# Recommendation kernel: field-by-field indices within each half block, and a regrouped last block

**Profile.** How to read it: one execution, slowest core, us unless ns; L and a number is a source line. 1 busy time by engine, 2 the same in 40 slices (tenths; PEclk the granted TensorE clock), 3 DMA queues, 4 the chain that set the end, 5 groups by cost and what they waited for, 6 DMA issues and landing times.

```text
span 519.6 us, 10527 instructions
## 1 busy us (share of the span) xinstructions
PE 369.9 (71%) x1888; PEld 305.5 (59%) x1888; DVE 280.9 (54%) x1126; ACT 88.0 (17%) x367; POOL 378.2 (73%) x406
## 2 busy tenths in 40 slices
PE   3657877768875767866678776677867677776775
PEld 1446756557754656855567665466756566665553
DVE  5156444566364566454666545465545566454852
ACT  1111121111211112021121202111121111211132
POOL 6777777777777777777777777777777777777750
PEclk9975756767596776776767777677766777777875
DMA  4222222222222222222222222222222222222110
GB/s 115 55 53 58 55 57 57 54 60 53 57 55 54 58 53 57 55 53 59 52 57 55 53 58 53 58 53 54 58 53 58 53 53 58 55 58 55 52 45 3
DMA packets 19842, 28.71 MB, mean 55 GB/s; under 512 B 10959, under 2 KB 13264, under 8 KB 19793
## 3 DMA queue, kind: packets, MB, share of 16 engines
q0 software_dynamic: 12800, 26.24, 19.4%
q1 hardware_dynamic: 4246, 1.67, 1.4%
q10 hardware_dynamic: 2760, 0.46, 0.5%
HBM read 28.31 MB, written 0.01 MB: 55 GB/s over the span
## 4 chain that ended last, share of the span: by engine, by line
POOL 52%; issue 21%; PE 15%; DMA 8%; ACTq 2%; ACT 1%; DVE 1%; POOLq 0%
POOL gathered L275 52%; DMA gathered<-in_emb,rows 8%; PE p_wide L573 8%; PE top_bank L628 2%; PE t_bank L558 2%; PE p_wide L612 1%; ACTq L340 1%; PE top_bank L655 1%; ACT vecs L295 1%; PE bottom_bank L642 1%; ACT dots L310 1%; ACTq L333 0%; ACTq L325 0%; PE t_bank L597 0%; POOLq L82 0%
## 5 line engine op out<-in xcount | busy, mean ns | idle before, releaser
L275 POOL DMA_INDIRECT gathered<-in_emb,rows x400 | 377.5, 944 | 123.9 <-issue 117.9
L469 DVE COPY dots<-p_wide 26x56 f32<-26x56 f32 x988 | 241.3, 244 | 213.3 <-PE p_wide L573 200.2
L573 PE MATMUL p_wide<-vecs 128*128 128x104 f32 x992 | 189.0, 369 | 11.9 <-ACT vecs L295 10.3
L558 PE MATMUL t_bank<-ident,gathered 128*128 128x128 f32 x389 | 108.8, 355 | 124.4 <-DMA gathered<-in_emb,rows 112.0
L573 PEld LDWEIGHTS p_wide<-vecs 128*128 128x128 f32 x992 | 177.4, 277 | 24.9 <-issue 20.9
L558 PEld LDWEIGHTS t_bank<-ident,gathered 128*128 128x128 f32 x389 | 60.4, 170 | 163.9 <-DMA gathered<-in_emb,rows 137.5
L295 ACT COPY vecs<-t_bank 128x494 f32<-128x494 f32 (+5 forms) x329 | 77.0, 299 | 382.8 <-PE t_bank L558 280.6
L628 PE MATMUL top_bank<-dots,tw_pair 128*128 128x128 f32 x210 | 37.1, 349 | 0.0
L628 PEld LDWEIGHTS top_bank<-dots,tw_pair 128*128 128x128 f32 x210 | 36.5, 269 | 0.0
L531 PE MATMUL bottom_bank<-first_sb 13*128 (+1 forms) x64 | 11.8, 306 | 4.1 <-DMA first_sb<-in_first 4.1
L531 PEld LDWEIGHTS bottom_bank<-first_sb 13*128 13x128 f32 x64 | 8.7, 193 | 6.6 <-DMA first_sb<-in_first 4.1
(11 more groups left out here) (37 smaller groups left out, 55.1 us busy)
## 6 DMA issues: line engine op xcount, KB each, us to landing
direct<-in_emb SPq DMA_DIRECT2D x1172, 0.5 KB
direct<-in_emb ACTq DMA_DIRECT2D x876, 0.5 KB
gathered<-in_emb,rows POOLq DMA_INDIRECT x400, 3.0
tw_pair<-in_pair_weights SPq DMA_DIRECT2D x1, 448.0 KB, 4.5
square_sb<-in_square SPq DMA_DIRECT2D x1, 227.5 KB, 3.0
index_sb<-in_index SPq DMA_DIRECT2D x1, 195.0 KB, 3.1
direct_at<-direct_byte SPq DMA_DIRECT2D x9, 0.5 KB, 3.6
first_sb<-in_first SPq DMA_DIRECT2D x1, 117.0 KB
```

Of the source, the lines that this page charges most:

```text
L275: nc.gpsimd.indirect_dma_start(gathered[:, par, k, :], None, table, bass.IndirectOffsetOnAxis(rows[:, b * GATHERS + k:b * GATHERS + k + 1] ...
L469: last = nc.vector.tensor_copy(to, at)
L558: last = nc.tensor.transpose(t_bank[c % 2][:, (k - k0) * P:(k - k0 + 1) * P], at, ident[:])
L573: last = nc.tensor.matmul(p_wide[m][:, cols:cols + QUADS * FIELDS], four.rearrange("p j f -> p (j f)"), four[:, :, 1:VECS], start=True, st ...
```

**Starting point.**

| what | value |
|---|---|
| time, median of 3 runs | 519.32 us (518.44 to 520.48) |
| the profiled execution's own time | 521.52 us |
| its span | 519.6 us |
| busy: PE / PEld / DVE / ACT / POOL | 369.9 / 305.5 / 280.9 / 88.0 / 378.2 us |
| chain that ended last, by engine | POOL 52%, issue 21%, PE 15%, DMA 8% |
| GpSimd's idle time before gathers | 117.9 us "issue", 4.0 us for L558, 2.1 us for the row numbers |
| granted TensorE clock | 0.728 mean; 0.50 to 0.51 from 500 us on |

**Reference program.**

```python
h = jax.nn.relu(dense_x @ bw1 + bb1)                    # 13 -> 256
x_bottom = jax.nn.relu(h @ bw2 + bb2)                   # 256 -> 128
sparse_embs = emb_tables[field_idx, sparse_x]           # (B, 26, 128)
combined = jnp.concatenate([x_bottom[:, None, :], sparse_embs], axis=1)
interactions = jnp.einsum('bfd,bgd->bfg', combined, combined)
x_int = interactions[:, rows, cols]                     # upper triangle, 351 values
x_final = jnp.concatenate([x_bottom, x_int], axis=-1)
t = jax.nn.relu(x_final @ tw1 + tb1)                    # -> 128
t = jax.nn.relu(t @ tw2 + tb2)                          # -> 64
return jax.nn.sigmoid(t @ tw3 + tb3)                    # -> 1
```

**Modification.** In blocks 0 to 30 the indices of each half block (32 samples) are laid out field by field: 32 samples of field 0, then 32 of field 1, and so on. The copy of a chunk is then one rectangle, or two where the chunk crosses from one half to the other, read from PSUM with a stride of 32 elements. The last block keeps its order sample by sample, and so has a second set of row offsets, with a `table_rows` call of its own. In the last block the tile that single-row DMAs fetch is tile 9 instead of tile 12, and its chunks are six, of 4, 3, 3, 1, 1 and 1 tiles. The order of the products, of the previous pair's layers 2 and 3, of its ReLU and sigmoid, and of the last pair's dense layer is changed with them.

```diff
-    t_last = [(0, 4), (4, 7), (GATHERS - 1, GATHERS), (7, 9), (9, 10), (10, 11), (11, 12)]
+    t_last = [(0, 4), (4, 7), (7, 10), (10, 11), (11, 12), (12, 13)]
     p_last = [(0, 8), (8, 12), (12, 16)]
+    def field_parts(k0, k1):
+        for h in range(2):
+            lo, hi = max(P * k0, HALF * FIELDS * h), min(P * k1, HALF * FIELDS * (h + 1))
+            if lo < hi:
+                yield lo - P * k0, hi - P * k0, HALF * h, lo // HALF - FIELDS * h, hi // HALF - FIELDS * h
...
 # GpSimd
-            pool.wait_ge(s_rows, 6)
+            pool.wait_ge(s_rows, 7)
...
-                fetched = (DIRECT, LAST) if i == PAIRS - 1 else (DIRECT,)
+                fetched = (DIRECT, END_TILE) if i == PAIRS - 1 else (DIRECT,)     # END_TILE = 9
...
 # ScalarE
-            def vectors(b, par, c, chunks=t_chunks):
+            def vectors(b, par, c):
                 act.wait_ge(s_trans, NT * b + c + 1)
-                for row, s, ns, f, w in segments(*chunks[c]):
-                    last = nc.scalar.copy(vecs[:, par, s:s + ns, 1 + f:1 + f + w],
+                for lo, hi, s, f0, f1 in field_parts(*t_chunks[c]):
+                    last = nc.scalar.copy(vecs[:, par, s:s + HALF, 1 + f0:1 + f1],
+                                          t_bank[c % 2][:, lo:hi].rearrange("p (f s) -> p s f", s=HALF))
+                last.then_inc(s_vecs, 1)
+            def last_vectors(c):
+                act.wait_ge(s_trans, NT * B_LAST + c + 1)
+                for row, s, ns, f, w in segments(*t_last[c]):
+                    last = nc.scalar.copy(vecs[:, 1, s:s + ns, 1 + f:1 + f + w],
                                           t_bank[c % 2][:, row:row + ns * w].rearrange("p (s f) -> p s f", f=w))
                 last.then_inc(s_vecs, 1)
...
-                vectors(2 * i + 1, 1, 0, t_last)
+                last_vectors(0)
                 shared_kept()
-                vectors(2 * i + 1, 1, 1, t_last)
-                vectors(2 * i + 1, 1, 2, t_last)
+                last_vectors(1)
                 last_kept(0)
-                vectors(2 * i + 1, 1, 3, t_last)
-                vectors(2 * i + 1, 1, 4, t_last)
-                vectors(2 * i + 1, 1, 5, t_last)
+                last_vectors(2)
+                last_vectors(3)
+                probability(i - 1)
+                last_vectors(4)
+                last_vectors(5)
                 last_kept(1)
-                vectors(2 * i + 1, 1, 6, t_last)
-                probability(i - 1)
                 last_kept(2)
...
 # VectorE
                 relu1(i - 1)
+                relu2(i - 1)
                 last_kept(0)
-                relu2(i - 1)
                 last_kept(1)
...
             for n in range(4):
-                table_rows(2 + (BLOCKS - 2) * n // 4, 2 + (BLOCKS - 2) * (n + 1) // 4, 3 + n)
+                table_rows(2 + (BLOCKS - 3) * n // 4, 2 + (BLOCKS - 3) * (n + 1) // 4, 3 + n)
+            table_rows(B_LAST, BLOCKS, 7, index_sb[:, GATHERS:2 * GATHERS])
...
 # TensorE
                 last_products(0, 0, 0, 4)
+                layer2(i - 1, False)
+                last_layer1_dense(i)
                 last_transposes(1)
+                layer3(i - 1)
                 last_products(1, 0, 4, 8, end=True)
                 last_transposes(2)
-                layer2(i - 1, False)
                 last_transposes(3)
-                last_products(2, 2, 15, 16)
-                last_products(3, 1, 8, 11)
+                last_products(2, 1, 8, 12, end=True)
                 last_transposes(4)
-                last_products(4, 1, 11, 12, end=True)
-                last_layer1_dense(i)
+                last_products(3, 2, 12, 13)
                 last_transposes(5)
-                last_products(5, 2, 12, 13)
-                layer3(i - 1)
-                last_transposes(6)
-                last_products(6, 2, 13, 15, end=True)
+                last_products(4, 2, 13, 14)
+                last_products(5, 2, 14, 16, end=True)
...
 # host
-    base = ((np.arange(per_block) % fields) * vocab).astype(np.int32).reshape(per_block // P, P).T
-    tiles = np.asarray(r_sparse_x).reshape(samples * fields // P, P)
+    base = (np.tile(np.repeat(np.arange(fields), HALF), 2) * vocab).astype(np.int32).reshape(per_block // P, P).T
+    base_last = ((np.arange(per_block) % fields) * vocab).astype(np.int32).reshape(per_block // P, P).T
+    sparse = np.asarray(r_sparse_x)
+    tiles = np.concatenate([sparse[:-BLOCK].reshape(-1, HALF, fields).transpose(0, 2, 1).reshape(-1, P),
+                            sparse[-BLOCK:].reshape(-1, P)])
```

More of the change, by code:

```diff
@@ L17 @@
 QUAD = P // QUADS
+HALF = BLOCK // 2
 BANK = 512
@@ L20 @@
 DIRECT = 0
+END_TILE = 9
 SP_ROWS, SP_LOADS = 72, (24, 24, 24)
@@ L48, in dlrm_kernel @@
     NT = len(t_chunks)
-    t_last = [(0, 4), (4, 7), (GATHERS - 1, GATHERS), (7, 9), (9, 10), (10, 11), (11, 12)]
+    t_last = [(0, 4), (4, 7), (7, 10), (10, 11), (11, 12), (12, 13)]
     p_last = [(0, 8), (8, 12), (12, 16)]
-    LAST = GATHERS - 1
     V_PIECES = (12, 12, 8)
+    def field_parts(k0, k1):
[3 more added lines that the diff above has]
+                yield lo - P * k0, hi - P * k0, HALF * h, lo // HALF - FIELDS * h, hi // HALF - FIELDS * h
     def segments(k0, k1):
@@ L96, in dlrm_kernel @@
         tw1_pair = sb("tw1_pair", [P, RUN, TOP1])
-        index_sb = sb("index_sb", [P, (1 + BLOCKS) * GATHERS + 2 * TURNS], I32)
+        index_sb = sb("index_sb", [P, (2 + BLOCKS) * GATHERS + 2 * TURNS], I32)
         xT_sb = first_sb[:, 0:SAMPLES]
@@ L180, in dlrm_kernel @@
         table_bytes = emb.rearrange("f v d -> (f v d)").bitcast(U8)
-        IDX = GATHERS + 2 * TURNS
+        IDX = 2 * GATHERS + 2 * TURNS
         HEAD = IDX + 2 * GATHERS
@@ L412, in _, with table_rows @@
         def _(dve):
-            def table_rows(b0, b1, done):
+            def table_rows(b0, b1, done, base=index_sb[:, 0:GATHERS]):
                 idx = index_sb[:, IDX + b0 * GATHERS:IDX + b1 * GATHERS].rearrange("p (b k) -> p b k", k=GATHERS)
-                base = index_sb[:, 0:GATHERS].unsqueeze(1).to_broadcast([P, b1 - b0, GATHERS])
+                base = base.unsqueeze(1).to_broadcast([P, b1 - b0, GATHERS])
                 nc.vector.tensor_scalar(wrap[:, b0:b1, :], idx, 0.0, float(VOCAB), ALU.is_lt, ALU.mult).then_inc(s_wrap, 1)
@@ L425, in direct_addresses @@
             def direct_addresses():
-                idx = index_sb[:, GATHERS + TURNS:IDX]
+                idx = index_sb[:, 2 * GATHERS + TURNS:IDX]
                 nc.vector.tensor_scalar(direct_wrap[:], idx, 0.0, float(VOCAB), ALU.is_lt,
@@ L434, in direct_addresses @@
                 nc.vector.scalar_tensor_tensor(out=direct_row[:], in0=direct_clip[:], scalar=0.0,
-                                               in1=index_sb[:, GATHERS:GATHERS + TURNS], op0=ALU.max,
+                                               in1=index_sb[:, 2 * GATHERS:2 * GATHERS + TURNS], op0=ALU.max,
                                                op1=ALU.add).then_inc(s_direct_math, 1)
@@ L590, in last_transposes @@
                         at = direct[:, 1, :]
-                    elif k == LAST:
+                    elif k == END_TILE:
                         pe.wait_ge(s_direct_sp[2], 16 * END_SP_ROWS)
@@ L741 @@
     per_block = BLOCK * fields
-    base = ((np.arange(per_block) % fields) * vocab).astype(np.int32).reshape(per_block // P, P).T
-    tiles = np.asarray(r_sparse_x).reshape(samples * fields // P, P)
+    base = (np.tile(np.repeat(np.arange(fields), HALF), 2) * vocab).astype(np.int32).reshape(per_block // P, P).T
[3 more added lines that the diff above has]
+                            sparse[-BLOCK:].reshape(-1, P)])
     per_pair = 2 * per_block // P
     turns = samples // PAIR
-    fetched = [per_pair * t + per_pair // 2 + DIRECT for t in range(1, turns)] + [-1]
+    fetched = [per_pair * t + per_pair // 2 + DIRECT for t in range(1, turns)] + [END_TILE - per_block // P]
     hid, emb = L0_rec_bw2.shape
@@ L767 @@
     ins = {
-        "index": np.concatenate([base, base[:, [DIRECT] * (turns - 1) + [-1]], tiles[fetched].T, tiles.T], axis=1),
+        "index": np.concatenate([base, base_last, base[:, [DIRECT] * (turns - 2)], base_last[:, [DIRECT, END_TILE]], tiles[fetched].T, tiles.T], axis=1),
         "first": np.concatenate([np.asarray(r_dense_x).T, np.asarray(L0_rec_bw1)], axis=1),
```

**Outcome.** Run time stayed within half a per cent, down by 0.3%.

The changed kernel takes 518.42 us (median of 20 runs, 517.23 to 520.03) against 520.24 us for the kernel before, timed in the same rounds (20 runs, 518.44 to 520.84). The ratio is 0.997, with a 95% interval of 0.9961 to 0.9978: some 0.3% faster, 1.6 to 1.8 us.

The account below looks back on a forecast made before the run. The prediction took GpSimd's gathers to pace 31 of the 32 blocks, so only the tail could gain: an earlier top layer, 2.8 us off, gives 516.5 us, between 514.4 and 518.3.

Parts of the forecast that it names:

- Nothing comes from the fewer copies, as GpSimd paces 31 blocks: Blocks 0 to 30: fewer ScalarE copies gain nothing, since no gather waits on them; last gather still starts near 502 us.
- Gathers of few tables might cost GpSimd more, up to 520.4 us or beyond: GpSimd, 387 gathers from four or five tables: 10 ns more each gives 520.4 us, 20 ns 524; chance 0.05.
- The last tile is no longer transposed late: TensorE, last block: fewer steps ahead, so the last tile's transpose runs to 505.7 us, after group 12's product ends about 505.3.
- The top layer starts 2.8 us earlier, at 509.3 instead of 512.13, at the same granted clock: Tail: after the last transpose come 0.6, 1.2 and 1.7 us of steps; top layer near 509.3 us instead of 512.13.
- The beginning of the tail stays where it was: Last block before its last transposes: the forecast gave no term for any change there.
- The copies to dots, 1.7 us behind the last product: End of the last block: the final copies to dots take 1.7 us after the last two groups, before the top layer.
- The clock in the tail is 0.50 in either case: Tail: granted clock 0.50 before and after, so the top layer keeps 3.33 us, layers 2, 3 and sigmoid 2.6 us.
- A higher clock in the tail would give 514.8 us: Tail: a higher granted clock would halve the top layer and bring the whole kernel to 514.8 us.
- The base: Whole kernel: the time before the change, 519.32 us, from which the forecast took 2.8 us off.

**Why the prediction was right in its mechanism and too large in its sum.**

The prediction was 516.5 us, within 514.4 to 518.3; the kernel takes 518.42 us, 0.1 us outside. It had put 0.55 on faster by over 0.5%, and the change was 0.3%. **The main cause of the measured gain is the new last block.** That block alone, with the old layout everywhere else, took 518.91 us beside 520.84 us for the kernel before, ratio 0.9969; the layout alone, with the old last block, took 520.74 us, ratio 1.0003. The new last block changes its tile of single-row DMAs, its chunks and its order together, and how much each of them gives was not measured apart.

Point by point:

- *Nothing comes from the fewer copies, as GpSimd paces 31 blocks.* Right. ScalarE lost 6.9 us of busy time, gathers stayed at 944 ns, the last one started at 501.99 instead of 501.96, and the layout alone moved nothing. (GpSimd has one wait longer than the 0.3 us that the prediction gave as the longest: 2.1 us for the row numbers at the start, the same in both kernels.)
- *Gathers of few tables might cost GpSimd more, up to 520.4 us or beyond.* This did not happen: 944 ns a gather before and after.
- *The last tile is no longer transposed late.* Right, with a small lag: it starts at 505.89 instead of 508.10, where 505.3 was forecast.
- *The top layer starts 2.8 us earlier, at 509.3 instead of 512.13, at the same granted clock.* This is the step that failed, in its size. In the profiled execution of the new kernel the top layer starts at 509.77, and the two profiled executions do differ by 2.9 us (521.52 and 518.60 us). What failed is the 512.13 that the gain was counted from. It is one execution's, 1.3 us slower than the median of its kernel over 20 runs (520.24 us), while that of the new kernel is 0.2 us above its own median; so the medians differ by 1.8 us. Its top layer starts 10.17 us after the last gather. With the old order it was 8.91 us in an execution with the new layout alone, and 9.69 us in one of the kernel before in which seven eighths of the product matmuls of 29 blocks were left out.
- *The beginning of the tail stays where it was.* The sum counted only the end, from the last transposes on, and put nothing for this. But the new order puts the previous pair's layer 2 and the dense layer on TensorE ahead of the transposes of tiles 4 to 6, and in the diff that could be seen. In the three traces with the old order, VectorE's first copies of the last block's products to `dots` start 1.42, 1.17 and 0.78 us before the last gather (1.12 in the mean). In four with the new order (the new kernel twice, the new last block with the old layout, and the new kernel with the same matmuls left out) they start 0.28 us before it and 0.37, 0.51 and 1.15 us after it (0.44 after in the mean). That is 1.6 us lost. From these copies to the top layer the old order takes 11.59, 10.08 and 10.47 us and the new one 8.06, 7.37, 8.03 and 7.36 us: 3.0 us won. What is left, 1.4 to 1.5 us at the start of the top layer, is about the 1.6 to 1.8 us measured.
- *What the new order has of those 1.6 us.* About 1.0 us, and only where TensorE comes late to the last block. From the first products of that block to VectorE's first copies, the old order took 3.23 us where it had no landing to wait for, and the new one 4.22 us in three executions (with the matmuls left out, 3.46 and 4.57 us). In the profiled execution of the kernel before TensorE came early, waited for the landing of tile 6, and took 4.34 us with the old order too. The rest lies ahead of every reordered instruction: the first products began 5.76, 4.40 and 4.24 us before the last gather in the traces with the old order, and 4.50, 4.20, 3.71 and 3.07 us in those with the new one. With the transposes of tiles 4 to 6 put first again the kernel took 517.81 us beside 518.08 us, too close to call over 6 and 5 runs, and its trace does not settle it, as TensorE came early there (5.68 us) and had the landing to wait for.
- *The copies to dots, 1.7 us behind the last product.* Right at the granted clock of 0.50: the last product ends at 507.91 in the profiled execution of the new kernel and the copies at 509.71, 1.8 us later. Too small where the clock is higher: in a second execution, with the clock at 1.00, the last product ended at 507.51 and the copies at 510.42, 2.9 us later, as VectorE did all 32 copies in 7.31 us with no pause. The new tail is then set by VectorE's copies and by when they can begin, not by TensorE's last products.
- *The clock in the tail is 0.50 in either case.* Wrong. In the profiled execution of the kernel before it was so from 501 us on. In that of the new kernel it was 1.00 up to 503 us and again from 514 us on, and there layers 2 and 3 took 0.40 and 0.38 us instead of 0.66 and 0.58. In the execution with the layout alone it was 1.00 up to 506 us.
- *A higher clock in the tail would give 514.8 us.* The execution of the new kernel with the clock at 1.00 from 500 to 515 us took 517.76 us. Its top layer was nearly halved, to 1.83 us, but started at 510.47, because TensorE had come to the last block only 3.07 us before the last gather.
- *The base.* The sum was taken off 519.32 us, a median of three; over 20 runs the same kernel takes 520.24 us. This 0.9 us and the 1.0 us by which the gain was too large (2.8 against 1.8) make the miss of 1.9 us. The tail, though, was read from an execution of 521.52 us: base and gain came from executions 2.2 us apart.

The clock in the tail by rows, first of the kernel with the layout alone, then of the kernel after in its second execution (the number behind the five busy times is the granted clock):

```profile
500.00:505.00 5.00, 3.26 (x23) 2.55 (x23) 3.25 (x13) 2.36 (x14) 2.83 (x3) 1.00 0.20 52
505.00:510.00 5.00, 3.67 (x14) 2.16 (x14) 2.68 (x14) 2.12 (x13) 0.00 (x0) 0.67 0.01 3
```

```profile
505.00:510.00 5.00, 2.35 (x18) 1.96 (x18) 4.67 (x23) 3.27 (x20) 0.00 (x0) 1.00 0.01 3
510.00:515.00 5.00, 2.61 (x18) 1.92 (x18) 1.08 (x4) 0.36 (x1) 0.00 (x0) 1.00 0.01 3
```

When TensorE comes to the last block goes with the clock just before it. From 490 to 495 us it was 1.00 and 0.97 in the two traces in which the first products began 5.76 and 5.68 us before the last gather, 0.81 where they began 4.50 us before it, and 0.50 in the other five, where it was 3.07 to 4.40 us. The rows of the kernel before, of the one with the transposes first, of the one with the layout alone, and of the new kernel in its second execution:

```profile
490.00:495.00 5.00, 3.19 (x26) 2.79 (x26) 3.98 (x17) 1.14 (x6) 3.78 (x5) 1.00 0.21 54
```

```profile
490.00:495.00 5.00, 3.49 (x26) 2.78 (x25) 4.71 (x21) 0.92 (x2) 3.78 (x5) 0.97 0.21 52
```

```profile
490.00:495.00 5.00, 3.95 (x18) 3.29 (x17) 3.91 (x16) 0.92 (x2) 3.78 (x4) 0.50 0.21 53
```

```profile
490.00:495.00 5.00, 4.18 (x19) 3.52 (x18) 3.65 (x15) 0.91 (x2) 3.78 (x5) 0.50 0.20 54
```

The same 14 matmuls of the last top layer took 3.35 us at 0.50 (1.2 GHz) and 1.83 us at 1.00 (2.4 GHz) in two executions of the same kernel. The Trainium skill's page "TensorE: Matmul & The Clock Gate", in "What's actually happening", says that the clock is gated by how busy TensorE has been recently, in two states, and that the moment varies between runs. The traces agree: from 500 us on, in stretches of 1 us, the granted clock is 0.50 or 1.00 but for the stretches in which it changes, and those in which it falls begin at 500 us in the kernel before, at 503 us in the new one and at 506 us in the one with the layout alone.

What stays open: whether a tail wholly at the full clock would make the two orders equal. The cut of TensorE's work that was to bring it about lowered the mean clock from 0.728 to 0.595 instead. Open too is what the transposes put first would gain where TensorE comes late; by the 3.23 and 4.22 us above up to 1.0 us is an estimate.

**What to carry to other kernels.**

When a block's order is changed on an engine that works in order, walk the whole block and not only its end: what was moved ahead of an early step can delay all that hangs on it, and here it cost up to 1.0 us of the 3.0 us that the end had won. Where one engine paces the whole kernel, freeing another one can be worth nothing, as here, and the kernel's time is that pace plus the tail. A gain of a few microseconds in a tail should be summed over more than one execution, and counted from a trace whose time is near the median, since the clock there differs from run to run. Before a trace is taken as proof of an edit, compare the two traces ahead of the first changed instruction: if they already differ there, that difference is not the edit's.

**What the runs showed of the hardware.**

Less work for TensorE went with a lower mean granted clock, and the kernel before became not faster but slightly slower: 521.51 us against 520.84 us, interval of the ratio 1.0004 to 1.003, though seven eighths of the products in 29 blocks were left out.

Most of what a small copy from PSUM costs VectorE does not depend on its size. In the last block of the kernel after a copy of 26x20 (26 partitions, 20 elements in each) took 188 ns in the mean, one of 26x28 198 ns, one of 26x40 228 ns and one of 26x56 254 ns: 66 ns more for 36 more elements. The Trainium skill's page "VectorE: DVE Perf Modes", in its section on the TRN2 errata, gives 120 cycles, plus the number of elements over a speed-up factor, at 0.96 GHz from PSUM to SBUF. With that factor at 1, an estimate for 28 elements is 154 ns. The trace has 44 ns more; the large fixed part it shows too.

Reading PSUM with a stride of 32 elements cost ScalarE little: a copy of 128x512 took 620 ns in the mean between 100 and 400 us of the kernel after, and one of 128x494 without that stride 575 ns in the kernel before, 1.21 ns and 1.16 ns an element. The two copies also write `vecs` in other patterns, so the stride is not shown apart from that.
